# A short convolution that reads its input from PSUM, and a rotary attention written out in another order

**Profiler page.** How to read it: one execution, slowest core, us unless ns; L and a number is a source line. 1 busy time by engine, 2 the same in 40 slices (tenths; PEclk the granted TensorE clock), 3 DMA queues, 4 the chain that set the end, 5 groups by cost and what they waited for, 6 DMA issues and landing times. The chain is left out here.

```text
span 5560.3 us, 98629 instructions
## 1 busy us (share of the span) xinstructions
PE 4206.1 (76%) x39449; PEld 2768.5 (50%) x39449; DVE 3152.4 (57%) x4799; ACT 2733.3 (49%) x4218; POOL 1980.0 (36%) x1513
## 2 busy tenths in 40 slices
PE   7898799699779848888487586777777776177668
PEld 3786488289568823333374572223323334165443
DVE  6445644744654427776134116898899896162442
ACT  5322422522332215556244447999999994062112
POOL 3332432333233232210222525666666662450000
PEclk9887888888888769999687798889989996587878
DMA  3000000000000022221010120221222122121000
GB/s 130 2 2 2 1 2 2 0 2 2 1 1 2 2 89 65 77 75 50 30 59 33 57 91 31 46 46 23 46 46 36 33 46 46 43 66 39 0 0 15
DMA packets 154491, 186.60 MB, mean 34 GB/s; under 512 B 79904, under 2 KB 120488, under 8 KB 150600
## 3 DMA queue, kind: packets, MB, share of 16 engines
q1 hardware_dynamic: 142440, 158.13, 10.7%
q0 software_dynamic: 11616, 22.39, 1.2%
HBM read 99.25 MB, written 83.04 MB: 33 GB/s over the span
## 5 line engine op out<-in xcount | busy, mean ns | idle before, releaser
L2185 ACT ACTIVATE strain_soft<-strain_soft,strain_pos 128x1024 f32<-128x1024 f32 x1024 | 1087.9, 1149 | 32.4 <-DVE strain_soft L2000 31.7
L2000 POOL TENSOR_TENSOR strain_soft<-strain_feats 128x1024 f32<-128x1024 f32 x384 | 838.7, 2192 | 450.1 <-PE strain_p_l L2123 439.5
L2123 PE MATMUL strain_p_l<-strain_soft,par_L 128*32 128x512 f32 x4096 | 600.2, 668 | 353.0 <-ACT strain_soft L2185 200.4
L2000 DVE TENSOR_TENSOR strain_soft<-strain_feats,strain_p_f 128x1024 f32<-128x1024 f32 x640 | 760.7, 1213 | 143.3 <-PE strain_p_l L2123 140.9
L2744 ACT ACTIVATE delta_ysb<-delta_ps 128x256 f32<-128x256 f32 (+1 forms) x384 | 146.6, 383 | 707.7 <-PE delta_ps L2531 616.4
L1433 ACT ACTIVATE heads_probs<-heads_p 128x512 f32<-128x512 f32 (+3 forms) x768 | 335.4, 490 | 292.8 <-PE heads_p L1331 246.1
L2466 POOL TENSOR_TENSOR delta_vT<-delta_vT,par_L0a 128x256 f32<-128x256 f32 x384 | 279.1, 741 | 481.8 <-DVE delta_tt L2825 214.2
L1472 DVE TENSOR_REDUCE heads_tops<-heads_p 128x2 f32<-128x1024 f32 (+3 forms) x384 | 351.3, 953 | 115.7 <-PE heads_p L1354 80.0
L2123 PEld LDWEIGHTS strain_p_l<-strain_soft,par_L 128*32 128x32 f32 x4096 | 90.1, 114 | 618.5 <-DVE strain_raw L2216 304.7
L2849 DVE SCALAR_TENSOR_TENSOR delta_acc<-delta_raw,par_L0a,delta_acc 128x1024 f32<-128x1024 f32 x216 | 367.1, 1722 | 26.8 <-ACT delta_acc L2692 21.7
L2442 POOL TENSOR_TENSOR delta_square<-delta_qkT 128x512 f32<-128x512 f32 x128 | 193.4, 1532 | 310.1 <-ACT delta_qkT L2680 310.1
(11 more groups left out here) (534 smaller groups left out, 8874.5 us busy)
## 6 DMA issues: line engine op xcount, KB each, us to landing
strain_band<-bands SPq DMA_DIRECT2D x16, 2048.0 KB, 7.8
heads_ring<-image SPq DMA_DIRECT2D x64, 256.0 KB, 3.9
bands<-strain_weight SPq DMA_DIRECT2D x32, 512.0 KB, 9.3
exp_got<-sent SPq DMA_DIRECT2D x97, 132.0 KB, 2.2
image<-heads_parts SPq DMA_DIRECT2D x48, 256.0 KB, 2.7
sent<-fill SPq DMA_DIRECT2D x26, 396.0 KB, 4.2
results<-heads_taken SPq DMA_DIRECT2D x32, 256.0 KB, 2.0
exp_home<-back SPq DMA_DIRECT2D x16, 512.0 KB, 3.7
```

What stands on the lines that cost most here:

```text
L2000: neng.tensor_tensor(soft[:, o % FOLD, :], feats[:, group % 2, order(o) + 1:order(o) + 1 + T], of, ALU.subtract).then_inc(sem, 1)
L2123: last = nc.tensor.matmul(p_l[quarter, m % 2, :], core.w("L2a_out")[:, at:at + 32], soft[:, 2 * pair + par, half * BLK:(half + 1) * BLK], ...
L2185: nc.scalar.activation(soft[:, o % FOLD, :], soft[:, o % FOLD, :], ACT.Gelu, bias=pos[:, order(o):order(o) + 1]).then_inc(gelu_s, 1)
```

**Old kernel.**

| what | before |
| --- | --- |
| time, median of 3 (range) | 5579.66 us (5577.76 to 5587.32) |
| profiled execution: time, span | 5562.09 us, 5560.3 us |
| granted TensorE clock, mean of the span | 0.84 |
| busy over the span: TensorE, VectorE, ScalarE, GpSimd | 4206.1, 3152.4, 2733.3, 1980.0 us |
| 70 to 145 us (convolution, first batch), 75 us long: TensorE, VectorE, ScalarE, GpSimd | 51.99, 73.98, 47.09, 42.19 us, clock 1.00 |
| 180 to 500 us (recurrence, first batch), 320 us long: TensorE, VectorE | 305.38, 142.25 us, clock 0.85 |
| 5130 to 5385 us (most of the rotary attention), 255 us long: TensorE, VectorE, ScalarE | 163.79, 112.28, 42.48 us, clock 0.84 |

**Computes.**

```python
x = x + _L0_attn_ref(xn, ...) + _L0_ffn_ref(xn, ...)   # then layers 1, 2 and 3
...
        def _causal_dw_conv_silu(x, w):
            C = x.shape[-1]
            y = jax.lax.conv_general_dilated(jnp.swapaxes(x, 1, 2), w[:, None, :], window_strides=(1,), padding=[(KS - 1, 0)], feature_group_count=C)
            return jax.nn.silu(jnp.swapaxes(y, 1, 2))
...
            q = _causal_dw_conv_silu(x @ Wq, conv_q).reshape(bsz, seq_len, H, KD)
            k = _causal_dw_conv_silu(x @ Wk, conv_k).reshape(bsz, seq_len, H, KD)
            v = _causal_dw_conv_silu(x @ Wv, conv_v).reshape(bsz, seq_len, H, VD)
            q = _l2norm(q)
            k = _l2norm(k)
...
    def _L3_attn_ref(x, Wq, bq, Wk, bk, Wv, bv, Wo, bo):
...
        Q = rope_rotate(x @ Wq + bq)
        K = rope_rotate(x @ Wk + bk)
        V = x @ Wv + bv
        A = jnp.einsum('btc,bsc->bts', Q, K) / jnp.sqrt(jnp.float32(C))
        causal = jnp.tril(jnp.ones((T, T), dtype=bool))
        A = jnp.where(causal, A, -jnp.inf)
        P = jax.nn.softmax(A, axis=-1)
        out = jnp.einsum('bts,bsc->btc', P, V)
        return out @ Wo + bo
```

**Modification.** In the convolution, a feature's two projections go to one of two pairs of PSUM banks. All four taps read PSUM: the first tap is that of the token itself and fills the whole tile, and the others add to the tile from token 1, 2 and 3 on. The copies to SBUF and the padded tile are gone. The sums of squares of two features are made together, by four products of 32 columns each into one bank in place of four of 128 columns into two; the copy, the transposes, the square root and one multiplication follow this new layout.

The rotary attention is written out for its four batches. The second half's projection comes after the values, and the last output product of the batch before it comes between the two. The first half's projection of the next batch is issued before the last two weighted sums, its input is copied during the scores, and the results of a batch are added during the next batch's rotation. VectorE now divides tile j directly after its exponential, and moves the transposes of tile j-1 before that. The semaphores of this stage start at 0. Unchanged lines, the renamed waits and the norms' later steps are cut here.

```diff
+            def project(b, u):
+                if u == 0:
+                    pe.wait_ge(x_s, b + 1)
+                    reach(pe, exp_s, b * QT)
+                else:
+                    pe.wait_ge(rotated_s, b * 4 + 2)
+                for n, name in enumerate(("L3_Wq", "L3_Wqs", "L3_Wk", "L3_Wks")):
+                    last = nc.tensor.matmul(p_four[:, n, :], core.w(name), x[:, u * BLK:(u + 1) * BLK], start=True, stop=True)
+                last.then_inc(proj_s, 1)
+
+            def values(b, u):
+                reach(pe, moved_s, b * turns + u - 1)
+                for t in range(4):
+                    tile = u * 4 + t
+                    last = nc.tensor.matmul(p_t[:, u, t * P:(t + 1) * P], x[:, tile * P:(tile + 1) * P], core.w("L3_Wv"),
+                                            start=True, stop=True)
+                last.then_inc(turn_s, 1)
...
+            def scores(b, j):
+                wide = (j + 1) * P
+                reach(pe, exp_s, b * QT + j - 1)
...
+            def joined(b, u):
+                pe.wait_ge(out_t_s, (b + 1) * QT)
+                reach(pe, out_s, b * 2 + u)
+                nc.tensor.matmul(p_y[:, :], core.w("L3_Wo"), out_t[:, u * BLK:(u + 1) * BLK], start=True, stop=True).then_inc(y_s, 1)
+
+            project(0, 0)
+            for b in range(NB):
                 for u in range(2):
-                    pe.wait_ge(rotated_s, b * 4 + (done + 2 * u))
-                    for n, name in enumerate(("L3_Wq", "L3_Wqs", "L3_Wk", "L3_Wks")):
-                        last = nc.tensor.matmul(p_four[:, n, :], core.w(name), x[:, u * BLK:(u + 1) * BLK], start=True,
-                                                stop=True)
-                    last.then_inc(proj_s, 1)
-                for u in range(2):
-                    pe.wait_ge(moved_s, b * turns + (done + u))
-                    for t in range(4):
-                        tile = u * 4 + t
-                        last = nc.tensor.matmul(p_t[:, u, t * P:(t + 1) * P], x[:, tile * P:(tile + 1) * P],
-                                                core.w("L3_Wv"), start=True, stop=True)
-                    last.then_inc(turn_s, 1)
-                pe.wait_ge(rotated_s, b * 4 + (done + 4))
+                    values(b, u)
+                if b > 0:
+                    joined(b - 1, 1)
+                project(b, 1)
+                pe.wait_ge(rotated_s, b * 4 + 4)
+                for j in range(QT + 2):
+                    if j < QT:
+                        scores(b, j)
+                    if 1 <= j <= QT:
+                        transposes(b, j - 1)
+                    if j == QT and b + 1 < NB:
+                        project(b + 1, 0)
+                    if j >= 2:
+                        weigh(b, j - 2)
+                joined(b, 0)
+            joined(NB - 1, 1)
...
+            def inputs(b):
+                reach(act, proj_s, b * 2)
+                reach(act, turn_s, (b - 1) * turns + 2 if b > 0 else 0)
+                nc.scalar.activation(x[:, :], core.normed[:, b * PADT + 4:b * PADT + 4 + T], ACT.Copy).then_inc(x_s, 1)
...
+                    if j == 1 and b + 1 < NB:
+                        inputs(b + 1)
...
+            def rotate(b, u):
+                half = slice(u * BLK, (u + 1) * BLK)
+                dve.wait_ge(proj_s, b * 2 + u + 1)
+                reach(dve, score_s, b * QT)
...
+            for b in range(NB):
+                rotate(b, 0)
+                if b > 0:
+                    result(b - 1, 0)
                 for u in range(2):
-                    half = slice(u * BLK, (u + 1) * BLK)
-                    dve.wait_ge(proj_s, b * 2 + (done + u + 1))
-                    for n, (to, bias) in enumerate(((q, "L3_bq"), (k, "L3_bk"))):
-                        link(nc.vector.scalar_tensor_tensor(out=part[:, :], in0=p_four[:, 2 * n, :], scalar=core.w(bias),
-                                                            in1=cos[:, half], op0=ALU.add, op1=ALU.mult))
-                        link(nc.vector.scalar_tensor_tensor(out=turned[:, :], in0=p_four[:, 2 * n + 1, :],
-                                                            scalar=core.w(bias + "s"), in1=sin[:, half], op0=ALU.add,
-                                                            op1=ALU.mult))
-                        nc.vector.tensor_tensor(to[:, half], part[:, :], turned[:, :], ALU.add).then_inc(rotated_s, 1)
-                        dve.wait_ge(rotated_s, b * 4 + (done + 2 * u + n + 1))
-                link.end()
-                for u in range(2):
-                    dve.wait_ge(turn_s, b * turns + (done + u + 1))
-                    nc.vector.tensor_tensor(
-                        value[:, u * 4:u * 4 + 4, :], p_t[:, u, :].rearrange("p (t c) -> p t c", t=4),
-                        core.w("L3_bv").rearrange("p (o c) -> p o c", o=1).to_broadcast([P, 4, P]),
-                        ALU.add).then_inc(moved_s, 1)
-                for j in range(QT + 2):
+                    keep_values(b, u)
+                if b > 0:
+                    result(b - 1, 1)
+                rotate(b, 1)
+                for j in range(QT + 1):
                     if j < QT:
-                        wide = (j + 1) * P
-                        dve.wait_ge(score_s, b * QT + (done + j + 1))
-                        nc.vector.tensor_reduce(top[:, j:j + 1], p_s[:, j % 2, 0:wide], AX_X, ALU.max).then_inc(top_s, 1)
-                        dve.wait_ge(exp_s, b * QT + done)
-                        dve.wait_ge(top_s, b * QT + (done + j + 1))
-                        nc.vector.tensor_scalar(ntop[:, j:j + 1], top[:, j:j + 1], -scale, None, ALU.mult).then_inc(ntop_s, 1)
-                    if 1 <= j <= QT:
-                        i = j - 1
-                        dve.wait_ge(exp_s, b * QT + (done + i + 1))
-                        nc.vector.reciprocal(inv[:, i:i + 1], total[:, i:i + 1]).then_inc(inv_s, 1)
-                        dve.wait_ge(inv_s, b * QT + (done + i + 1))
-                        nc.vector.tensor_scalar(probs[:, i % 2, 0:(i + 1) * P], probs[:, i % 2, 0:(i + 1) * P],
-                                                inv[:, i:i + 1], None, ALU.mult).then_inc(norm_s, 1)
-                        move(b, i)
-                for u in range(2):
-                    to = core.stream_block(b, u)
-                    dve.wait_ge(y_s, b * 2 + (done + u + 1))
-                    nc.vector.scalar_tensor_tensor(out=to, in0=p_y[:, :], scalar=core.w("L3_bo"), in1=to, op0=ALU.add,
-                                                   op1=ALU.add).then_inc(out_s, 1)
+                        highest(b, j)
+                    if j >= 1:
+                        move(b, j - 1)
+                    if j < QT:
+                        weights(b, j)
+            for u in range(2):
+                result(NB - 1, u)
...
-        raw, acc = st.sb("raw", [P, 2, TAPS - 1 + T]), st.sb("acc", [P, 2, T])
+        gated, acc = st.sb("gated", [P, 2, T]), st.sb("acc", [P, 2, T])
...
+        def projected(i):
+            return ps[:, i % 2 * 2:i % 2 * 2 + 2, :].rearrange("p u t -> p (u t)")
...
-                def norms(i):
-
+                def norms(k):
+
+                    pe.wait_ge(nt_s, b * (4 * DH) + (done + 4 * k + 4))
+                    for m in range(4):
+                        nc.tensor.matmul(ps[m * 32:(m + 1) * 32, 6, :], core.w("pick_head")[:, P - 1 - k:P - 1 - k + 32],
+                                         square[:, m, :], start=(k == 0), stop=(k == DH - 1),
+                                         tile_position=(0, m * 32)).then_inc(sq_s, 1)
+
+                for i in range(FEATS):
+                    if i >= 4 and i % 2 == 0:
+                        norms(i // 2 - 2)
+                    pe.wait_ge(conv_s, b * (FEATS * 3) + (done + 3 * max(i - 1, 0)))
                     for u in range(2):
-                        pe.wait_ge(nt_s, b * (4 * DH) + (done + 2 * i + u + 1))
-                        nc.tensor.matmul(ps[:, 6 + u, :], core.w("pick_head")[:, P - 1 - i:2 * P - 1 - i],
-                                         square[:, (2 * i + u) % 4, :], start=(i == 0), stop=(i == 2 * DH - 1)).then_inc(sq_s, 1)
-
-                for i in range(FEATS):
-                    if i >= 3:
-                        norms(i - 3)
-                    for u in range(2):
-                        pe.wait_ge(rawc_s, b * (FEATS * 2) + (done + 2 * i + u - 1))
-                        nc.tensor.matmul(ps[:, u, :], core.w("L0a_qkv")[:, i * P:(i + 1) * P], core.norm_block(b, u),
+                        nc.tensor.matmul(ps[:, i % 2 * 2 + u, :], core.w("L0a_qkv")[:, i * P:(i + 1) * P], core.norm_block(b, u),
                                          start=True, stop=True).then_inc(proj_s, 1)
...
-                    act.wait_ge(conv_s, b * (FEATS * 3) + (done + max(3 * i - 3, 0)))
-                    for u in range(2):
-                        act.wait_ge(wo_s, b * 2 + done)
```

(132 more changed lines are left out.)

19 lines of the change are left out of this document (6 added, 13 removed).

**Forecast.** It took VectorE's taps to bound the convolution, and TensorE and VectorE taking turns to set the rotary stage. Savings add: 5579.7 - 95 - 59 = about 5426 us, range 5392 to 5464.

**Effect.** Faster: a run takes 3.2% less time than it did.

The changed kernel took 5398.73 us (median of 4 runs, 5396.77 to 5401.84) beside 5578.71 us for the kernel before (median of 4, 5570.72 to 5587.32): 180 us less, a ratio of 0.9678 with a 95% interval of 0.9661 to 0.9694. The profiled execution took 5401.84 us, with a span of 5399.7 us at a mean granted clock of 0.83. The profiled execution of before (5562.09 us) is quicker than all its timed runs, so the two traces account for only 160.6 of the 180 us.

A forecast was written before the change was run, and what follows sets the result against it.

The forecast's parts named there:

- the convolution is bound by VectorE's taps: Gated delta rule's convolution: VectorE's taps take 367.1 us, with only 26.8 us of idle time before them.
- these are slow because GpSimd squares beside them: Convolution taps: slow ones fall beside GpSimd's squares reading SBUF; a PSUM input should cut 1.722 to 1.28 us each.
- all of the 95 us: Convolution: 216 taps, each going from 1.722 to 1.28 us, save about 95 us of the kernel's time.
- ScalarE's copies of the projections to SBUF were hidden and bring nothing: Convolution: the removed ScalarE copies had run hidden under the taps, so removing them saves nothing.
- The rotary attention at 59 us: Rotary stage: TensorE and VectorE take turns; the new order saves about 59 us over boundaries, first batch and score loops.
- about 255 us long: Rotary stage: said to last about 255 us, with TensorE busy for 164 and VectorE for 112.
- The score loops were put at 6 us each: Rotary attention's four score loops: normalising a tile before the next maximum is taken saves 6 us in each.
- The overlap at the boundaries and in the first batch: Rotary attention: earlier input and projection, values beside the rotation; 10 us at each of three boundaries, 5 in the first batch.
- TensorE's busy time as a floor: Rotary stage: TensorE's 164 us of busy time was taken as a floor under the stage's length.
- The way to a slower kernel: Convolution: PSUM taps beside TensorE's writes take 2.2 us instead of 1.72, costing 104 us: about 5625 us; slower given 0.02.

**Why the prediction was right in its sum, and where its terms were off.**

The forecast was 5426 us (5392 to 5464), a saving of 154 us: 95 in the convolution and 59 in the rotary attention. The kernel took 5398.73 us, 180 us less than before (160.6 us between the two traces). The main causes are two, of about equal size: the convolution's taps no longer meet GpSimd's reads in SBUF, and the rotary attention's score loop no longer puts VectorE's and TensorE's work of a tile in one line. That the sum stayed in its range is in part luck: inside the rotary term one part was too small and another too large.

**That the convolution is bound by VectorE's taps, and that these are slow because GpSimd squares beside them: right.** The busy time of the taps (VectorE's multiply-adds of the convolution) fell from 367.1 to 271.2 us, 95.9 against the forecast 95. With the squares cut to 8 columns and the taps still reading SBUF, a tap took 1284 ns on average, as from PSUM (1280), and the kernel 5490.01 us beside 5587.9. So PSUM is no quicker to read; it is only out of GpSimd's way. Both engines' operations were longer beside each other: a tap took 1943 ns at the median before and 1281 after, a square 1532 on average before and 1039 after. The Trainium skill, SBUF — State Buffer, section on the two separate sides, says that VectorE with two SBUF inputs and a GpSimd operation that reads SBUF contend for one pair of ports, and that whichever starts first holds it for its whole instruction while the other is blocked. The trace agrees, here in the timelines of both engines before the change (start us, duration us):

```profile
101.93 2.12 DVE L2849 SCALAR_TENSOR_TENSOR delta_acc<-delta_raw,par_L0a,delta_acc 128x1024 f32<-128x1024 f32 x1
101.93 1.04 POOL L2442 TENSOR_TENSOR delta_square<-delta_qkT 128x512 f32<-128x512 f32 x1 [2.31 <-ACT delta_qkT L2680]
102.93 2.02 POOL L2442 TENSOR_TENSOR delta_square<-delta_qkT 128x512 f32<-128x512 f32 x1
104.09 1.94 DVE L2849 SCALAR_TENSOR_TENSOR delta_acc<-delta_raw,par_L0a,delta_acc 128x1024 f32<-128x1024 f32 x1
```

The first square takes its 1.04 us and the tap beside it 2.12 instead of 1.28, ending 1.08 us after the square. The second square then ends 0.90 us after that tap, and the next tap 1.08 us after that square: they go by turns. A square of only 8 columns, which took 194 ns at the shortest, took up to 1187 beside a tap.

**That all of the 95 us reach the end: right, as far as traces of this scatter can tell.** The whole delta rule (convolutions and recurrences) became 85.0 us shorter between the two traces, but that of the kernel before was a quick one: two kernels in which only the rotary attention differed took 1906.8 and 1907.7 us for it, against its 1898.1. Over three traces with the old convolution and its full squares and four with the new one the means are 1904.2 and 1810.1 us, 94 apart. In the first batch the convolution, up to the input copy behind it, fell from 94.5 to 70.2 us, which is 97 us over four batches. The rest of that batch, up to the squares of its outputs, went from 354.9 to 358.3 us at a granted clock of 0.81 instead of 0.83. With the convolution changed alone the same code took 352.1 us at 0.84 and the stretch was 90.2 us shorter, so this share varies between executions and isn't a price of the change.

**That ScalarE's copies of the projections to SBUF were hidden and bring nothing: right.** With them kept, and the squares cut to 8 columns, the delta rule took 1814.6 us against 1807.9 with the convolution part alone, a difference as large as that between kernels with the same convolution (1806.5 to 1813.1).

**The rotary attention at 59 us: too small; the stretch fell by 89.0 us, from 274.2 to 185.2.** That was the step that missed, and inside it two terms were mis-sized in opposite directions. The stage was also read as about 255 us long; that was a window inside it.

- The score loops were put at 6 us each, 24 in all. VectorE's new order alone (each tile divided right after its exponential, ahead of the next tile's maximum), in the kernel before, shortened the stretch by 57.5 us and the kernel from 5584.3 to 5514.93; putting the old order back into the changed kernel lengthened the stretch by 66.1 us, from 185.2 to 251.3. In the second batch the loop, from the first maximum to the end of the last copy, went from 39.9 to 24.4 us, 15.5 us a batch. I read TensorE's 52.2 us of waiting for the divided rows, but not VectorE's waits for the scores on the other side of the same circle (24.3 us for the two widest tiles, 2.4 after), which the order removes too.
- The overlap at the boundaries and in the first batch was put at 35 us. With the batches one after another again the stretch was 21.7 us longer. By the whole time that is 5410.39 against 5398.73 us, ratios to the kernel before of 0.9688 and 0.9678 with intervals that overlap, so only the trace shows it.
- The remaining 9.8 us lie between the loop order alone (216.7) and the serial batches written out (206.9): the loop written out, its waits on constants, and two fewer loads of ScalarE's table in the stretch. These were not separated.

**TensorE's busy time as a floor: wrong.** I took TensorE's 164 us in that window as fixed. In the rotary stretch it went from 175.7 to 146.5 us for the same 736 products recorded, as the granted clock rose from 0.84 to 0.92. With the new order alone it was 157.4 us, at 0.90. Fillers (products whose results nobody reads) in TensorE's waits, with the old order, raised the clock to 0.99 and shortened the stretch from 274.2 to 242.2 us, though they added 58.2 us of work. So part of the rotary gain comes through the clock: an order that lets TensorE wait less also makes its products quicker. The Trainium skill, TensorE: Matmul & The Clock Gate, part 1, says that "the default state is throttled, and activity releases the throttle"; the run with the fillers agrees. How much of the 89.0 us goes by the clock and how much by the waits was not separated; 29.2 us of TensorE's own work is what the traces show. The clock alone doesn't do it: the old order with fillers still took 242.2 us at 0.99, and the new order alone, without fillers, 216.7 at 0.90.

**The way to a slower kernel, taps of 2.2 us from PSUM beside TensorE's writes: it did not happen.** The longest tap took 1284 ns, while TensorE wrote other banks of the same tile. No row gave the 2.2 us.

What stays open is the last stage. Its code is unchanged, and it took 177.1 us before and 185.8 after, at a clock of 0.78 and 0.74. It took 187.0 us with the convolution part alone, 185.3 with the rotary batches one after another, 182.6 with the fillers, 177.9 with the old loop order put back, 177.0 with the small squares and 174.5 with the new loop order alone. So it doesn't follow either part; why it varies was not tried.

**What to carry to other kernels.**

In a loop that two engines hand back and forth, look at the waits on both sides of the circle, and let each engine do for tile j what the other waits for before it starts on tile j+1: this alone took 57.5 us off a stretch of 274.2. A busy time of TensorE taken in a stretch with waits is not a floor, since shorter waits also raise its granted clock (0.84 to 0.90 with the new order alone). Where VectorE's two-input operations in SBUF vary in length, see what GpSimd does at that time; an input left in PSUM gave back 95.9 us of 367.1.

**What the runs showed of the hardware that was not expected.**

- 128 useless products made a stretch faster: 274.2 to 242.2 us, with the real products at 135.0 us instead of 175.7 and the clock at 0.99 instead of 0.84.
- GpSimd pays for its meeting with VectorE as well: the squares fell from 1532 to 1039 ns when the taps' input moved to PSUM. Even a square of 8 columns took up to 1187 ns beside taps that read SBUF, and 194 at the shortest.
- The same code ran at different granted clocks in different kernels: 352.1 to 358.3 us for the rest of the first delta rule batch (0.84 to 0.81), and 174.5 to 187.0 us for the last stage (0.79 to 0.74). Differences of some 10 us in a span of 5400 should not be put down to a change of the code.
